# Four stages of a four-layer network re-staged on one core: expert weights by DMA, two heads' scores side by side, a pipelined linear attention, a moved sum of squares

### What does this kernel compute?

```python
# experts (stages m0, m1, m2): every expert is computed for every token, weighted by w
g = jnp.einsum('th,ehi->tei', x, w1)
u = jnp.einsum('th,ehi->tei', x, w3)
a = jax.nn.silu(g) * u * combine[:, :, None]     # combine: 0 but for the top K
out = jnp.einsum('tei,eih->th', a, w2)
# causal attention (a1), 16 heads of 8
attn = softmax(q @ k.T * scale + mask);  out = attn @ v @ w_out + b_out
# linear attention (a2)
Q = _l2norm(x @ W_q.T);  K = _l2norm(x @ W_k.T);  V = x @ W_v.T
out = Q * (jnp.sum(K * V, axis=1, keepdims=True) / C)
# differential attention (a3): two softmaxes per head, not causal
w = probs[:, :, 0] - lam * probs[:, :, 1]
# local attention with a gated feed-forward (f3), two layers
q = l2norm(q) * qs;  k = l2norm(k) * ksc;  q, k = rotary_xpos(q, k)
```

### What was edited?

- Experts: weights stay fp32, are transposed batch by batch, written to a scratch in DRAM and read back by DMA with each expert's row repeated over that expert's hidden units, into `spread`. The matmul with the 0/1 matrix is gone. The router of a batch runs among the tiles of the batch before; the loop over batches is unrolled and tiles run on over the end of a batch.
- Causal attention: pass2 takes both heads of a slot at once, the heads' matmuls alternating between partitions 0 to 63 and 64 to 127.
- Differential attention: the parts of q and k are stored so that one DMA loads up to three terms; the first batch's split is on DVE, and its k strips are loaded from ACT's queue.
- Linear attention: channel sums come spread over all partitions from a matmul with a full matrix of ones, the inverse norm is exp(-0.5 ln x), and the engines are unrolled a batch apart.
- Local attention: `norm_sums` is the last call of PE's half step, `cross` and `keep_straight` are done earlier in DVE's.

```diff
-def moe(nc, tag, X, Y, PS, C, W, kind, E, K, NT):
...
+def moe(nc, tag, X, Y, PS, C, W, kind, E, K, sizes, chunks, ring, scratch):
+    units = [e for e, n in enumerate(sizes) for _ in range(n)]
+    NT = -(-len(units) // P)
+    EW = len(sizes) if kind != "top_softmax" else E
     NV = E + 8 - K
     NR = W["router"].shape[1]
     SENT, PICKED = -3e38, 3e38
+    LAG, KEEP = 2, 2
+    PICK, MARK, WEIGH, TURN = (0, 0, 1, 3) if NT == 5 else (0, 1, 2, 4)
+    FIRST, REST = slice(0, TT), slice(TT, NTOK)
+    chunk_of = [c for c, n in enumerate(chunks) for _ in range(n)]
+    NC = len(chunks)
...
+        @block.sync
+        def _(sp):
+            for b in range(NB):
+                sp.wait_ge(rows_kept.sem, rows_kept.at(b, 1))
+                sp.dma_start(by_batch[b], rows[:, b % 2, :]).then_inc(written[b % 2].sem, 16)
+                sp.wait_ge(written[b % 2].sem, written[b % 2].at(b // 2, 16))
+                for f in range(len(chunk_of)):
+                    c = chunk_of[f]
+                    if b >= ring and (f == 0 or chunk_of[f - 1] != c):
+                        sp.wait_ge(hid_ready.sem, hid_ready.at(b - ring, last_of[c] + 1))
+                    for first, end, e in pieces(f):
+                        sp.dma_start(spread[first:end, b % ring, f, :],
+                                     by_batch[b, e:e + 1, :].to_broadcast([end - first, T]))\
+                          .then_inc(loaded[b % ring][c].sem, 16)
...
+            def turn(b):
+                pe.wait_ge(wt_ready.sem, wt_ready.at(b, 1))
+                if b >= 2:
+                    pe.wait_ge(rows_kept.sem, rows_kept.at(b - 2, 1))
+                for t in range(TT):
+                    mm = pe.transpose(PS[0:EW, 4 + b % 2 if b else 6, bass.ts(t, P)], wt[:, b % 2, t, :], C["ident"])
+                mm.then_inc(turned.sem, 1)
+            def enter(b, f):
+                if b * NT + f >= 2:
+                    pe.wait_ge(silu_ready.sem, silu_ready.at(b, f - 1))
+                pe.matmul(PS[:, (b * NT + f) % 2, :], W["gate"][:, bass.ts(f, P)], X[:, b, :],
+                          start=True, stop=True).then_inc(gate_ready.sem, 1)
+                if b * NT + f >= 2:
+                    pe.wait_ge(prod_ready.sem, prod_ready.at(b, f - 1))
+                pe.matmul(PS[:, 2 + (b * NT + f) % 2, :], W["up"][:, bass.ts(f, P)], X[:, b, :],
+                          start=True, stop=True).then_inc(up_ready.sem, 1)
+            def down(g):
+                b, f = divmod(g, NT)
+                pe.wait_ge(hid_ready.sem, hid_ready.at(b, f + 1))
+                if f == 0 and b >= 2:
+                    pe.wait_ge(out_kept.sem, out_kept.at(b - 2, 1))
+                pe.matmul(PS[:, 6 + b % 2, :], W["down"][:, bass.ts(f, P)], hid[:, g % 3, :],
+                          start=(f == 0), stop=(f == NT - 1)).then_inc(hid_used.sem, 1)
             C["weights"](pe, tag)
...
+            def scores(n):
+                into = PS[:, 3, bass.ds(n * 32, NR)] if n < TT else PS[:, 4 + n // 16, bass.ds(n % 16 * 32, NR)]
+                return pe.matmul(into, X[:, n // TT, bass.ts(n % TT, P)], W["router"], start=True, stop=True)
+            for n in range(TT):
+                mm = scores(n)
             mm.then_inc(logits_ready, 1)
...
+            for n in range(TT, 5 * TT):
+                scores(n)
+            turn(0)
+            for n in range(5 * TT, NTOK):
+                mm = scores(n)
+            mm.then_inc(logits_ready, 1)
             for b in range(NB):
...
                 for f in range(NT):
...
-                    pe.matmul(PS[:, 4 + f % 2, :], W["sel"][:, bass.ts(f, P)], partsT[:, b, :],
...
+                    enter(b, f)
+                    if b * NT + f >= LAG:
+                        down(b * NT + f - LAG)
+                    if f == TURN and b + 1 < NB:
+                        turn(b + 1)
+            for g in range(TILES - LAG, TILES):
+                down(g)
...
+            def keep_rows(b):
+                act.wait_ge(turned.sem, turned.at(b, 1))
+                if b >= 2:
+                    act.wait_ge(written[b % 2].sem, written[b % 2].at(b // 2 - 1, 16))
+                act.copy(rows[:, b % 2, :], PS[0:EW, 4 + b % 2 if b else 6, :]).then_inc(rows_kept.sem, 1)
...
             for b in range(NB):
...
                 for f in range(NT):
+                    g = b * NT + f
                     dve.wait_ge(silu_ready.sem, silu_ready.at(b, f + 1))
                     dve.wait_ge(up_ready.sem, up_ready.at(b, f + 1))
...
+                    dve.tensor_tensor(prod[:, g % 2, :], silu[:, g % 3, :], PS[:, 2 + (b * NT + f) % 2, :], ALU.mult)\
                        .then_inc(prod_ready.sem, 1)
+                    if f < len(chunk_of) and (f == 0 or chunk_of[f - 1] != chunk_of[f]):
+                        dve.wait_ge(loaded[b % ring][chunk_of[f]].sem,
+                                    loaded[b % ring][chunk_of[f]].at(b // ring, 16 * in_chunk[chunk_of[f]]))
+                    if g >= 3:
+                        dve.wait_ge(hid_used.sem, hid_used.at(b, f - 2))
                     dve.wait_ge(prod_ready.sem, prod_ready.at(b, f + 1))
...
+                    dve.tensor_tensor(hid[:, g % 3, :], prod[:, g % 2, :], spread[:, b % ring, f, :], ALU.mult)\
                        .then_inc(hid_ready.sem, 1)
...
-TERMS = [(0, 0), (0, 1), (1, 0), (0, 2), (2, 0), (1, 1)]
+                    if f == KEEP and b >= 1:
+                        add_x(b - 1)
+                    if b + 1 < NB:
+                        if f == PICK:
+                            pick(b + 1)
+                        if f == MARK:
+                            mark(b + 1)
+                        if f == WEIGH:
+                            weigh(b + 1)
+            add_x(NB - 1)
...
-            def pass2(slot, u):
+            def pass2(slot, k):
                 b, g = divmod(slot, NG)
...
+                if k == 0:
                     pe.wait_ge(q_max_ready.sem, q_max_ready.at(slot, 1))
...
+                behind = 6 * slot + 2 * k - 1
+                if behind > 0:
+                    pe.wait_ge(exped.sem, behind)
                 for st in range(TT):
                     kind, at = PLACE[st]
...
+                    if kind == k:
+                        for j in range(2):
+                            rows = slice(64 * j, 64 * j + 64)
+                            pe.matmul(PS[:, 4 + (2 * k + j) % 3, at:at + T - st * P],
+                                      k_str[rows, b % 2, g, bass.ts(st, P)], q_max[rows, slot % 2, st * P:T],
+                                      start=True, stop=False)
+                        for j in range(2):
+                            mm = pe.matmul(PS[:, 4 + (2 * k + j) % 3, at:at + P], C["ident_bf"], W["mask_t"],
+                                           start=False, stop=True)
+                            if st == LAST[k]:
+                                mm.then_inc(shifted.sem, 1)
...
                     pass2(slot, 0)
...
-                    pass2(slot, 1)
                 if ahead is not None:
                     pass1(ahead, 1)
                 if slot >= 2:
                     products((slot - 2) // 2, 2 * (slot % 2))
                 if now:
-                    pass2(slot, 2)
...
-                    pass2(slot, 3)
+                    pass2(slot, 1)
                 if 0 <= slot + 1 < SLOTS:
                     turn_max(slot + 1)
                 if slot >= 2:
                 if ahead is not None:
                     pass1(ahead, 2)
                 if now:
-                    pass2(slot, 4)
...
-                    pass2(slot, 5)
+                    pass2(slot, 2)
...
+        def split(eng, b):
+            eng.wait_ge(qk_kept.sem, qk_kept.at(b, 4))
+            eng.wait_ge(parts_out.sem, parts_out.at(b, 0))
+            eng.tensor_tensor(parts[:, :, 0, :], qk[:, :, :], rot[:, :, :], ALU.add)
+            eng.tensor_tensor(qk[:, :, :], qk[:, :, :], rot[:, :, :], ALU.add).then_inc(split_step.sem, 1)
+            eng.wait_ge(split_step.sem, split_step.at(b, 1))
+            eng.tensor_tensor(qk[:, :, :], qk[:, :, :], parts[:, :, 0, :], ALU.subtract)\
+               .then_inc(split_step.sem, 1)
+            eng.wait_ge(split_step.sem, split_step.at(b, 2))
+            eng.tensor_tensor(parts[:, :, 1, :], qk[:, :, :], nil[:, :, :].to_broadcast([P, 2, T]), ALU.add)\
+               .then_inc(split_step.sem, 1)
+            eng.wait_ge(split_step.sem, split_step.at(b, 3))
+            eng.tensor_tensor(parts[:, :, 2, :], qk[:, :, :], parts[:, :, 1, :], ALU.subtract)\
+               .then_inc(parts_ready.sem, 1)
+        def load_strips(eng, b, half, n):
+            tile = (q_str, k_str)[n]
+            for row, count in BLOCKS:
+                for j in range(HG):
+                    first = 32 * j + 4 * row
+                    at = ((16 * half + j) * 6 + 3 * n + (3 - count if n else 0)) * 4
+                    src = bass.AP(tensor=scratch.tensor, offset=scratch.offset + at * T,
```

(153 more changed lines are left out.)

336 lines of the change are left out of this document (106 added, 230 removed).

### What did one profiled run look like?

How to read it: one execution, slowest core, us unless ns; L and a number is a source line. 1 busy time by engine, 2 the same in 40 slices (tenths; PEclk the granted TensorE clock), 3 DMA queues, 4 the chain that set the end, 5 groups by cost and what they waited for, 6 DMA issues and landing times. The chain is left out here.

```text
span 4953.1 us, 72123 instructions
## 1 busy us (share of the span) xinstructions
PE 4102.1 (83%) x25042; PEld 1679.7 (34%) x25042; DVE 3092.0 (62%) x4763; ACT 2775.1 (56%) x4420; POOL 1597.3 (32%) x1123
## 2 busy tenths in 40 slices
PE   5777777778699998996799995888888788888887
PEld 0222222234244434444444441222222244444443
DVE  6899999964455545541544555887878365555554
ACT  7999999952344451233222224776667455555554
POOL 8999999950122200000000003111210032322331
PEclk9998999977899998996799996999999699999999
DMA  1333323240122200000100001000010122222221
GB/s 62 54 54 49 49 46 53 44 82 10 29 42 45 43 27 0 0 2 0 45 0 0 0 13 38 27 22 25 22 32 11 56 71 60 64 61 61 62 62 40
DMA packets 166496, 181.43 MB, mean 37 GB/s; under 512 B 84240, under 2 KB 117648, under 8 KB 165392
## 3 DMA queue, kind: packets, MB, share of 16 engines
q1 hardware_dynamic: 166160, 177.05, 16.3%
HBM read 78.42 MB, written 35.65 MB: 23 GB/s over the span
## 5 line engine op out<-in xcount | busy, mean ns | idle before, releaser
L1510 POOL TENSOR_TENSOR a_dmg<-a_d_pad 128x1856 f32<-128x1856 f32 (+3 forms) x256 | 1002.8, 3978 | 40.1 <-PE PS L1617 25.0
L1189 ACT ACTIVATE a_probs<-PS 128x512 f32<-128x512 f32 x1024 | 538.3, 603 | 304.1 <-PE PS L1022 303.8
L1238 DVE TENSOR_REDUCE a_mx<-PS 128x2 f32<-128x1024 f32 x512 | 603.0, 1220 | 141.8 <-PE PS L1009 133.4
L1819 DVE SCALAR_TENSOR_TENSOR a_bond<-a_a_pad,a_pos,PS 128x512 f32<-128x512 f32 (+3 forms) x1024 | 665.8, 717 | 0.3 <-PE PS L1617 0.3
L252 ACT ACTIVATE m_silu<-PS 128x512 f32<-128x512 f32 x344 | 205.4, 597 | 743.3 <-PE PS L223 734.0
L342 DVE TENSOR_TENSOR m_prod<-m_silu,PS 128x512 f32<-128x512 f32 x344 | 236.6, 688 | 437.3 <-PE PS L226 437.3
L1699 ACT ACTIVATE a_dmg<-a_dmg,w_a 128x1856 f32<-128x1856 f32 (+3 forms) x256 | 489.6, 1912 | 3.8 <-POOL a_dmg L1510 3.8
L1691 ACT ACTIVATE a_bond<-a_bond 128x1856 f32<-128x1856 f32 (+3 forms) x256 | 466.8, 1823 | 29.1 <-DVE a_bond L1819 27.9
L1617 PE MATMUL PS<-a_dmg,w_a 128*32 128x480 f32 (+3 forms) x2048 | 281.2, 622 | 131.7 <-ACT a_dmg L1699 131.3
L1617 PE MATMUL PS<-a_bond,w_a 128*32 128x480 f32 (+3 forms) x2048 | 281.1, 622 | 124.5 <-ACT a_bond L1691 111.6
L223 PE MATMUL PS<-X,w_m 128*128 x688 | 352.5, 594 | 2.4 <-DVE m_partsT L332 2.4
(11 more groups left out here) (294 smaller groups left out, 6831.1 us busy)
## 6 DMA issues: line engine op xcount, KB each, us to landing
f_swap<-f_crossed SPq DMA_DIRECT2D x512, 64.0 KB, 2.0
scratch<-a_probs SPq DMA_DIRECT2D x64, 256.0 KB, 11.0
f_v_even<-f_v SPq DMA_DIRECT2D x128, 128.0 KB, 2.3
strip_scratch<-a_parts SPq DMA_DIRECT2D x48, 128.0 KB, 2.4
strip_scratch<-a_parts SPq DMA_DIRECT2D x8, 768.0 KB, 3.3
a_q_str<-strip_scratch SPq DMA_DIRECT2D x384, 16.0 KB
a_k_str<-strip_scratch SPq DMA_DIRECT2D x384, 16.0 KB
w_m<-m_f_dram SPq DMA_DIRECT2D x1, 4640.0 KB, 14.1
```

What stands on the lines that cost most here:

```text
L1189: act.activation(probs[:, step % RING, j, :], PS[:, 4 + v % 3, :], ACT.Exp)\
L1238: dve.tensor_reduce(mx[:, g % 2, tt, 2 * pr:2 * pr + 2], PS[:, bank:bank + 2, :], AX, ALU.max, negate=True).then_inc(maxed.sem, 1)
L1510: return pool.tensor_tensor(dmg[:, n % RING, :, t0:], later, own, ALU.subtract)
L1819: m = dve.scalar_tensor_tensor(bond[:, n % RING, c, t0:], a_pad[:, g, d + t0:d + T], pos[:, d:d + 1], PS[:, OWN + g, t0:], ALU.add, ALU.su ...
```

### How fast was the old version?

| | before |
|---|---|
| median of 3 runs | 4945.74 us |
| profiled execution, its own time | 4954.92 us |
| its span | 4953.1 us |
| PE / DVE / ACT / POOL busy | 83% / 62% / 56% / 32% |
| layer norm and m0 (1128 to 1298 us) | 170 us, PE busy 149.8, granted clock 0.87 |
| layer norm and m2 (2358 to 2957 us) | 599 us, PE busy 571.9, granted clock 0.96 |
| layer norm and start of a3 (2957 to 3050 us) | 93 us, PE busy 39.7, granted clock 0.61 |

### Did it help?

The kernel now needs 7.4% less time.

The changed kernel took 4576.99 us, the median of 4 runs (4566.31 to 4596.35), against 4941.12 us for the kernel before in the same comparison (4931.07 to 4957.24): a ratio of the means of 0.9265, 95% interval 0.9223 to 0.9307, and 364 us less by the medians. The profiled execution has a span of 4570.0 us (4953.1 before).

The account below looks back on a forecast made before the run. TensorE was taken to bound experts and causal attention, a chain of waits linear attention, with one wait costing local attention TensorE time; 75 + 45 + 65 + 85 + 15 + 50 = 335 us off 4946 gave 4611, predicted as 4610, range 4520 to 4715.

Parts of the forecast that it names:

- Experts: 120 forecast: Expert stages: dropping the spreading matmul saves 75 us over 344 tiles, hiding the router and closing batch gaps 45.
- The other term: Expert stages: router's work for seven batches moves under the tiles and batch-end gaps close, 15 us a stage, 45 together.
- the way to the other side: Expert tiles wait for spread loads, 4.2 us instead of 2.8, costing 480 us: about 5090 us; chance of slower 0.02.
- Local attention: 50 forecast: Local attention: moving the sums last fills most of TensorE's 104.2 us wait, later norms give some back: 50 us saved.
- Causal attention: 65 forecast: Causal attention, pass2: two heads' matmuls side by side save 77 us, of which 65 taken.
- Linear attention: 85 forecast: Linear attention: one batch a step, about 5 us each, needs some 50 us instead of 138: 85 saved.
- Differential attention: 15 forecast: Differential attention: a shorter split and half the loads ahead of the first scores save 15 us.

### Why was the prediction right, and where its terms were off?

The forecast was 4610 us within 4520 to 4715, and 4577 was measured. TensorE was named as the bound of most changed stages, and the gain is time taken off TensorE or off what it waited for: its busy time fell from 4102.1 to 3856.2 us, and its idle time from 851 to 714 us. That the total came within 33 us is partly luck: terms that were too small (local and causal attention, 69 us short together, the experts 9) met ones that were too large (linear attention by 27 us, differential attention by 9). By parts:

**Experts: 120 forecast, 128.6 measured, right in both terms.** The forecast said that the spreading matmul costs TensorE 0.22 us a tile, 75 us over 344 tiles, and that VectorE and ScalarE are not the bound. With that matmul alone taken out of the kernel before, the three stages took 70.9 us less. The other term, 45 us for the router's hiding and closed gaps, measured 64.5 us in the start of the stages alone: from the load of the weights to the first gate projection it took 52.6, 51.9 and 60.1 us before and 33.8, 32.5 and 33.8 after. In m2, most of the 26.3 us between 60.1 and 33.8 was one wait of TensorE for the router of all tokens (engine, line, what it waited for, us in total, times, longest):

```profile
PE PS L205 <- DVE m_parts L329: 21.0, 1, 21.0
```

70.9 and 64.5 are 6.8 us more than the 128.6 that the stages gained. What took that back is the router's own work on TensorE, which now stands among the tiles: a batch's four transposes of its experts' weights take 0.43 us,

```profile
2189.91 0.60 PE L245 MATMUL PS<-w_const,m_wt 128*32 128x128 f32 x4
2190.34 1.02 PE L251 MATMUL PS<-X,w_m 128*128 128x512 f32 x2
```

and seven batches in three stages make 9 us of it. The gap at the end of each batch, which the forecast wanted closed, was small: what is left for it by this account is 2 to 4 us. The router's start was the gain. The reloads took nothing from TensorE. In m0, the stage with the fewest tiles per batch, VectorE waited for them,

```profile
DVE m_hid L420 <- DMA m_spread<-scratch: 13.1, 14, 2.8
```

but TensorE was busy 108.9 of the 109.9 us from m0's first gate projection to its end. m1 and m2 show no such wait, although DMA moved 97 and 105 GB/s there. So the way to the other side, reloads that don't keep pace and tiles of 4.2 us, did not happen. No row stood behind the 4.2 us, and its total of 5090 us was added up wrongly: 480 us more than tiles of 2.8 us also means that the 75 us of the spreading matmul are not saved, about 5165 us by its own terms.

**Local attention: 50 forecast, 97.6 measured, the largest error.** The forecast took the 104 us that TensorE stood before the sums of squares and gave half of it back to later norms. Some was given back, but less than that, and two things on the other side were left out. TensorE's new order alone (the sums as the last call of a half step, VectorE's order left as before) brought 94.5 us; VectorE's new order alone brought 40.6, and on top of TensorE's only 3.1, since both act on the same wait: it was 103.8 us with neither, 72.2 with VectorE's order, 31.8 with TensorE's and 23.9 with both. The 3.1 us are less than the 5 us by which repeats of the stage differ.

TensorE's idle time in the stage fell by 67.6 us (188.5 to 120.9). The wait for the squares lost 80.2 of its 104.2 us. Three later waits grew by 34.5 us: for the squares of the second norm from 1.4 to 18.3, for the first two matmuls of the gated feed-forward from 3.5 to 13.2 and from 0 to 7.9. After the change (engine, line, what it waited for, us in total, times, longest):

```profile
PE PS L2390 <- ACT f_sq_mid L2488: 18.3, 15, 1.4
PE PS L2395 <- ACT f_gelu L2502: 11.1, 14, 1.2
PE PS L2399 <- DVE f_gated L2631: 7.9, 13, 0.6
```

The first thing left out is that another wait, for the attention's exponentials, lost 21.2 us (47.4 to 26.2). The second is the busy time, down by 30.0 us (871.2 to 841.2) over the same 6328 instructions, with the granted clock up from 0.94 to 0.96 and a matmul of the sums down from 718 to 627 ns. This went with fewer stops rather than shorter ones: before the change TensorE stopped 98 times for the squares, with VectorE's order alone also 98 times (72.2 us together, a matmul 715 ns), with TensorE's order alone 30 times (634 ns), and with both 16 times (627 ns).

**Causal attention: 65 forecast, 86.0 measured, mechanism right, size off.** The cause is that the two heads' score matmuls lie on different halves of the partitions and, issued one behind the other, overlap: with the same calls and waits but each score followed by its own mask, the stage took 535.5 us, against 454.0 changed and 540.0 before. The Trainium skill says in TensorEngine Tiling (Array Packing), Key Properties, that tiles work independently and can run matmuls in parallel; the trace agrees, pass2's scores being busy 80.3 us instead of 157.9. The forecast priced the scores alone, by their busy time. Starts tell it better. Before, the two heads with 512 columns and their masks took 1600.36 to 1601.32, 0.96 us:

```profile
1600.36 0.39 PE L568 MATMUL PS<-a_q_max,a_k_str 64*128 64x512 bf16 x1
1600.68 0.23 PE L570 MATMUL PS<-wb_a,wb_const 128*128 128x128 bf16 x1
1600.84 0.39 PE L568 MATMUL PS<-a_q_max,a_k_str 64*128 64x512 bf16 x1
1601.16 0.23 PE L570 MATMUL PS<-wb_a,wb_const 128*128 128x128 bf16 x1
1601.32 0.23 PE L548 MATMUL PS<-a_k_str,a_q_str 64*128 64x128 bf16 x2
```

After, 1501.36 to 1501.90, 0.54 us:

```profile
1501.36 0.39 PE L643 MATMUL PS<-a_q_max,a_k_str 64*128 64x512 bf16 x2
1501.68 0.28 PE L647 MATMUL PS<-wb_a,wb_const 128*128 128x128 bf16 x2
1501.90 0.23 PE L623 MATMUL PS<-a_k_str,a_q_str 64*128 64x128 bf16 x2
```

The second score is hidden (0.32 us), and the two masks, now behind each other, take 0.22 instead of 0.32. A slot has four blocks, whose starts in the same timelines give 0.32, 0.27, 0.21 and 0.16 us for scores and 0.10 each for masks; that is 1.36 us, and 64 slots give 87 us: 61 from scores, where the forecast had 77, and 26 from masks, which it did not have. The forecast also cut 12 us off because TensorE was busy 362 of 402 us; that stretch had been cut at 1700 us, while the stage ran to 1837.7 and TensorE was busy 496 of 540.

**Linear attention: 85 forecast, 57.5 measured, the step that failed.** The forecast supposed that one batch follows another in about 5 us, and named no row for it. It took 8.3 to 11.1 us, 9.9 in the mean, on a chain: q and k are projected into the buffer that q_n of two batches ago frees, but on TensorE the sums of the last batch stand behind that projection, and logarithm, exponential and the normalised k and q follow them. With the sums in front of the projection the stage took 75.6 us and a batch 6.5, which recovers 20.6 of the 27.5 us. The chain costs twice: waiting on it, TensorE had a granted clock of 0.86 over the stage, and the four projections of a batch took up to 3.78 us, where they took 1.98 or 1.99 in every waiting batch with the sums first. The Trainium skill has in TensorE: Matmul & The Clock Gate, Part 1, a gate that passes half or all of the clock's pulses by how busy the engine has been; these two durations, nearly 2 to 1, agree with it.

What the 57.5 us are made of stays open, because the change did two things at once. It made the batches overlap in part, and it gave the stage a cheaper form of the norm: TensorE has 112 instructions in the stage where it had 336, and is busy 63.1 us where it was 105.6. Before the change the first batches followed one another in 16.1 to 17.2 us, with nothing overlapping. An estimate for the new form with nothing overlapping, from the durations of its instructions at the higher clock (1.98 + 1.02 + 1.88 + 1.11 + 1.06 + 0.69 + 0.68 + 0.68 + 0.75 us), is 9.9 us, as much as a batch took in the mean and 1.6 us more than its one step at that clock. So most of the gain may be the cheaper form; no run took the two apart.

**Differential attention: 15 forecast, 5.6 measured.** From the load of the weights to the first scores it was 62.3 us before and 55.8 after. The forecast counted the shorter split (11.0 to 6.2 us) and the halved number of loads. But storing the parts in six pieces rather than one put the first strip load 5.4 us behind the store's issue instead of 3.3, and the first scores still came 15.6 us after the first load (19.3 before); that the strips of q and k, now loaded at once, share the DMA engines is likely, but no run took it apart. Nor did the split begin earlier by moving to VectorE: it stood 3.8 us there for buffers that GpSimd was still clearing, and began 28.7 us after the load of the weights (28.8 before). No row stood behind the forecast's 15 us, and the 5.6 us are less than the stage varied by between runs.

**Main cause, outright:** 129 us from the experts (71 of it the spreading matmul, most of the rest the router's start), 98 from the local attention (94.5 with the sums of squares moved to the end of TensorE's half step alone), 86 from the causal attention (81.5 of it two heads' matmuls overlapping), 58 from the linear attention (a cheaper norm and batches that overlap in part, not taken apart).

### What carries over to other kernels?

When other work can be put in front of a stop that recurs, price more of the wait than half: here 104 us of waiting were worth 98. Look on one side for waits that grow behind it (35 us here) and on the other for waits that shrink with it (21) and for the clock's share (30); that share went with the number of stops more than with their total length. Price matmuls by the distance between starts, with what stands next to them, not by their busy time. Before giving a software pipeline the time of its busiest engine, walk the order of calls on each engine once: a call that stands behind a wait for the next batch puts two batches on one chain, whatever buffers there are.

### What did the hardware show?

- Two mask matmuls on the whole array (128x128, bf16) took 0.16 us each, start to start, when each stood between matmuls on half of the rows, and 0.11 each behind one another (0.22 for the pair).
- Rows repeated by DMA from DRAM over 96 partitions, 192 KB each, landed in a median of 2.9 us. With the smaller pieces and everything else, the DMA engines moved 105 GB/s through m2, beside a TensorE that was busy 529 of 534 us at a granted clock of 0.98.
